# One exponential and one maximum instruction for two heads in neighbouring banks

**Profile.** One profiled execution on the slowest core, in us unless ns is written; L12 is line 12 of the kernel. 1 busy time (PEld: TensorE's weight loads), 2 busy tenths in 40 slices (PEclk: granted clock), 3 DMA queues, 4 the chain that ended last, 5 costly groups with the idle time before them and its releaser, 6 DMA issues. The chain is left out here.

```text
span 2113.7 us, 41178 instructions
## 1 busy us (share of the span) xinstructions
PE 1633.7 (77%) x15004; PEld 1086.7 (51%) x15013; DVE 1295.6 (61%) x2482; ACT 1062.3 (50%) x1732; POOL 529.9 (25%) x559
## 2 busy tenths in 40 slices
PE   6999849999827999940196899999399999716665
PEld 4767536666513444310185666766266777403443
DVE  6676227777353444779674566776266776338997
ACT  4878505666502223976421356666125666505665
POOL 1354430243420000009411001112200223233443
PEclk9999957999858999975598899999669999857888
DMA  2332246665240000000011444443334554220000
GB/s 66 94 97 74 83 92 124 147 153 145 84 141 0 0 0 0 0 0 0 20 40 38 81 85 84 80 88 59 77 87 124 137 139 118 85 75 11 20 24 26
DMA packets 243961, 147.96 MB, mean 70 GB/s; under 512 B 114128, under 2 KB 242896, under 8 KB 243792
## 3 DMA queue, kind: packets, MB, share of 16 engines
q1 hardware_dynamic: 243792, 145.65, 27.7%
HBM read 81.11 MB, written 64.49 MB: 69 GB/s over the span
## 5 line engine op out<-in xcount | busy, mean ns | idle before, releaser
L642 DVE TENSOR_REDUCE self_neg_max<-self_bank 128x2 f32<-128x512 f32 x256 | 158.9, 683 | 114.5 <-PE self_bank L429 114.2
L642 DVE TENSOR_REDUCE shared_neg_max<-shared_bank 128x2 f32<-128x512 f32 x256 | 160.2, 680 | 99.9 <-PE shared_bank L429 99.9
L642 DVE TENSOR_REDUCE cross_neg_max<-cross_bank 128x2 f32<-128x512 f32 x256 | 159.4, 682 | 79.1 <-PE cross_bank L429 79.0
L1538 PE MATMUL ffn_bank<-ffn_down_t,ffn_o_whole 128*128 128x256 f32 x384 | 85.5, 385 | 127.0 <-ACT ffn_o_whole L1527 123.8
L511 ACT ACTIVATE shared_probs<-shared_bank 128x512 f32<-128x512 f32 x256 | 133.5, 602 | 52.4 <-PE shared_bank L421 52.2
L511 ACT ACTIVATE cross_probs<-cross_bank 128x512 f32<-128x512 f32 x256 | 133.6, 600 | 50.7 <-PE cross_bank L421 50.3
L511 ACT ACTIVATE self_probs<-self_bank 128x512 f32<-128x512 f32 x256 | 135.0, 600 | 47.2 <-PE self_bank L421 46.3
L429 PE MATMUL cross_bank<-cross_rows 16*128 16x256 f32 x1024 | 142.8, 444 | 6.6 <-DMA cross_rows<-turned 6.6
L1538 PEld LDWEIGHTS ffn_bank<-ffn_down_t,ffn_o_whole 128*128 128x128 f32 x384 | 73.5, 193 | 139.4 <-issue 122.9
L429 PE MATMUL shared_bank<-shared_k_rows,shared_rows 16*128 16x256 f32 x1024 | 140.2, 433 | 3.0 <-DMA shared_rows<-shared_rows_turned 2.6
L421 PE MATMUL cross_bank<-cross_rows 17*128 17x256 f32 x1024 | 133.8, 409 | 10.1 <-ACT cross_probs L511 4.0
(11 more groups left out here) (256 smaller groups left out, 3872.1 us busy)
## 6 DMA issues: line engine op xcount, KB each, us to landing
phase_heads<-phase_heads_t SPq DMA_DIRECT2D x16, 512.0 KB, 2.9
turned<-cross_xc_t SPq DMA_DIRECT2D x16, 512.0 KB, 5.7
cross_rows<-turned SPq DMA_DIRECT2D x64, 128.0 KB, 4.2
cross_heads<-cross_heads_t SPq DMA_DIRECT2D x16, 512.0 KB, 4.9
self_rows_turned<-self_qk_t SPq DMA_DIRECT2D x16, 512.0 KB, 2.9
self_rows<-self_rows_turned SPq DMA_DIRECT2D x64, 128.0 KB, 4.3
shared_heads<-shared_heads_t SPq DMA_DIRECT2D x16, 512.0 KB, 2.9
x_all<-in__x_dram SPq DMA_DIRECT2D x16, 256.0 KB, 3.2
```

What stands on the lines that cost most here:

```text
L642: nc.vector.tensor_reduce(neg_max[:, u % 2, plain_head(i), :], bank("plain", u * H + i)[:, :].rearrange("p (t s) -> p t s", t=NT), AXX, AL ...
L1538: mm = nc.tensor.matmul(banks[4 * k + t][:, 0:D], o_whole[:, k, m, t * P:t * P + P], down_t[:, m, :], start=(m == 0), stop=(m == M - 1))
```

**Old kernel.**

| | before |
|---|---|
| median of 3 runs | 2123.72 us (2123.09 to 2132.91) |
| profiled execution | 2115.48 us, span 2113.7 us |
| TensorE busy | 1633.7 us (77%) |
| VectorE busy | 1295.6 us (61%) |
| ScalarE busy | 1062.3 us (50%) |
| maxima, 256 instructions in each of three stages | 159.4, 158.9, 160.2 us (cross, self, shared) |
| exponentials, 256 instructions in each of three stages | 133.6, 135.0, 133.5 us |

**Reference program.**

```python
def _L1_xattn_ref(x, context, Wq, Wkv, Wo):      # shared stage
    ...
    sim = jnp.einsum('bhnd,btd->bhnt', q, k)
    att = jax.nn.softmax(sim, axis=-1)
    y = jnp.einsum('bhnt,btd->bhnd', att, v)
    y = y.transpose(0, 2, 1, 3).reshape(b, n, d)
    return y @ Wo
...
x = _layernorm(x + _L0_attn_ref(x, ...))                        # phase
x = _layernorm(x + _L0_xattn_ref(x, ctx_1024, ctx_1024, ...))   # cross: 16 heads of 16 columns
x = _layernorm(x + _L0_ffn_ref(x, ...))                         # ffn
x = _layernorm(x + _L1_attn_ref(x, ...))                        # self: 16 heads of 16 columns
x = _layernorm(x + _L1_xattn_ref(x, ctx_1024, ...))             # shared: 16 query heads, one key and value head
x = _layernorm(x + _L1_ffn_ref(x, ...))                         # ternary
```

**Change tried.** All eight banks become one tensor, so that an access may run over two banks. The exponentials of heads h and h+1 are one instruction of 1024 columns where their two banks are neighbours, and the maxima of two plain heads likewise; it waits for both heads and raises its semaphore by two at its end. Where the first bank is the last of the eight, the two heads keep an instruction each.

```diff
@@ -197,7 +197,7 @@
         w_sb = {name: sb("w_" + name, [P, DT, w.shape[1]]) for name, w in weights.items() if name.startswith("w")}
         LOADS = len(weights) + (2 * DT - 1 if own else 0) + (8 if shared else 0)
 
-        banks = [stack.enter_context(nc.psum_tensor(f"{kind}_bank{i}", [P, 2 * S], F32)) for i in range(ring.size)]
+        banks = stack.enter_context(nc.psum_tensor(f"{kind}_banks", [P, ring.size, 2 * S], F32))
 
         weights_in, set_up, ones_ready = sem("weights_in"), sem("set_up"), sem("ones_ready")
         c_in = sem("c_in")
@@ -218,7 +218,12 @@
         base_ready, rstd_ready, normed = sem("base_ready"), sem("rstd_ready"), sem("normed")
 
         def bank(name, number):
-            return banks[ring.bank((name, number))]
+            return banks[:, ring.bank((name, number)), :]
+
+        def together(name, number):
+
+            at = ring.bank((name, number))
+            return [(0, banks[:, at:at + 2, :])] if at + 1 < ring.size else [(0, banks[:, at:at + 1, :]), (1, banks[:, 0:1, :])]
 
         def x_rows(u):
             return x_all[:, u * NT:u * NT + NT, :]
@@ -504,11 +509,14 @@
         @block.scalar
         def _(act):
             def exp(n, h):
-                act.wait_ge(scores_ready, n * H + h + 1)
+
                 half = h // 8
                 if h % 8 == 0:
                     wait(act, made[f"V{half}"], n)
-                nc.scalar.activation(probs[:, half, h % 8, :], bank("scores", n * H + h)[:, :], ACT.Exp, scale=exp_scale).then_inc(exp_done, 1)
+                for i, two in together("scores", n * H + h):
+                    count = two.shape[1]
+                    act.wait_ge(scores_ready, n * H + h + i + count)
+                    nc.scalar.activation(probs[:, half, h % 8 + i:h % 8 + i + count, :], two, ACT.Exp, scale=exp_scale).then_inc(exp_done, count)
 
             def move_values(u, half):
                 if own:
@@ -561,7 +569,7 @@
             act.wait_ge(set_up, 3)
             for n in range(FIRST, LAST + 1):
                 for h in range(H):
-                    if in_range(n):
+                    if h % 2 == 0 and in_range(n):
                         exp(n, h)
                     if h == 3 and in_range(n - 1):
                         move_values(n - 1, 1)
@@ -638,9 +646,11 @@
             def take_max(u, i):
                 if i == 0:
                     wait(dve, max_turned, u - 1)
-                dve.wait_ge(plain_ready, u * H + i + 1)
-                nc.vector.tensor_reduce(neg_max[:, u % 2, plain_head(i), :], bank("plain", u * H + i)[:, :].rearrange("p (t s) -> p t s", t=NT),
-                                        AXX, ALU.max, negate=True).then_inc(max_taken, 1)
+                for a, two in together("plain", u * H + i):
+                    count, h = two.shape[1], plain_head(i) + a
+                    dve.wait_ge(plain_ready, u * H + i + a + count)
+                    nc.vector.tensor_reduce(neg_max[:, u % 2, h:h + count, :], two.rearrange("p h (t s) -> p h t s", t=NT),
+                                            AXX, ALU.max, negate=True).then_inc(max_taken, count)
 
             def turn_max(u):
                 dve.wait_ge(max_taken, u * H + H)
@@ -700,7 +710,7 @@
                 if own and in_range(n):
                     take_v(n)
                 for i in range(H):
-                    if in_range(n + AHEAD):
+                    if i % 2 == 0 and in_range(n + AHEAD):
                         take_max(n + AHEAD, i)
                     if i == 5 and shared and in_range(n + 6):
                         turn_x(n + 6)
```

**After the run.** The kernel now needs 1.4% more time.

| | before | after |
|---|---|---|
| median | 2123.4 us (2120.98 to 2132.91, 4 runs) | 2156.19 us (2149.04 to 2162.5, 4 runs) |
| after / before | | 1.0145, 95% interval 1.0098 to 1.0192 |
| profiled execution | 2115.48 us, span 2113.7 us | 2152.76 us, span 2151.0 us |
| exponentials, instructions (cross, self, shared) | 256 each | 143, 144, 148 |
| maxima, instructions | 256 each | 141, 143, 144 |

A forecast was written before the change was run, and what follows sets the result against it. It took TensorE to bound the steady part; a mean delay of 0.3 us in about 154 quarters adds 46 us, the stage ends give back some 8 us: 2162 us, range 2122 to 2192.

The forecast's parts named there:

- What sets the pace: Steady part of the shared stage: TensorE busy 50.00 of 50 us, so shorter ScalarE (30) and VectorE (35) work saves nothing.
- The main cause: Behind two pairs of heads: the piece takes the first scores' bank, freed only when the merged exponential ends; TensorE stands still.
- The size of the delay: Piece in each quarter: starts 0.2 to 0.45 us later, mean 0.3; about 154 of 168 quarters, +46 us.
- The steps: In a quarter: merged exponential takes 1.02 us, starts 0 to 0.1 us later, ends at 1312.42 to 1312.52 instead of 1312.00.
- The gain at the ends: Ends of the stages, only scores or only maxima: ScalarE and VectorE set the pace; merged instructions give back some 8 us.
- The maxima: Merged maxima in the stages: their later release of banks falls under the piece and costs nothing.
- 1.13 for two: ScalarE: two single exponentials estimated at about 1.13 us, against 1.02 us for a merged one.

**Why the prediction was right.**

**What sets the pace.** The prediction said that TensorE sets it in the steady part, and that shorter work on ScalarE and VectorE saves nothing there. That held: with the exponentials single again and the maxima merged, VectorE's work in 150 us of the self stage was 100.58 us instead of 102.70, and TensorE's 149.93 instead of 149.92.

**The main cause.** It said that the piece (the job of TensorE behind two pairs of heads) takes the bank of the first head's scores, and that a merged exponential gives it back late. That is the cause of the measured loss. With every exponential and maximum as before the change, and only the first head's count withheld until the second exponential is done, a batch of the self stage took 20.24 us, against 20.33 with the change and 19.37 before; TensorE's busy time in the steady 150 us fell from 149.92 to 145.32 us, against 144.58, and the time between first and last exponentials rose by 24.1 of the change's 28.7 us. Its whole time was only 1.0089 of the time before (1.0060 to 1.0119), where the change has 1.0145: in its profiled execution some 10 us came back ahead of the first exponentials, at a higher granted clock. With the exponentials single again TensorE was busy for 149.93 us, and the kernel took 1.0019 of the time before (0.9985 to 1.0053). With exponentials merged only in the second pair of each quarter, whose banks no piece of that quarter waits for first, it was busy for 149.92.

**The size of the delay.** It said 0.2 to 0.45 us, less where the second pair starts late, 0.3 in the mean, 46 us in all. In the quarter with a single projection the piece came 0.36 us later. The steps held: the merged exponential took 1.02 us as estimated, and started 0.10 us later, as both heads' scores are waited for. Of 0.52 us that the bank came late, 0.16 fell into slack. But the mean was too large: over a steady batch of the self stage the four quarters lost 0.96 us, 0.24 each, and from a stage's first exponential to the first of its 15th batch the three stages took 225.7, 273.5 and 263.8 us (cross, self, shared) instead of 218.1, 264.3 and 250.5. That is 30.1 us, not 46: 0.20 us for each of the 150 quarters whose first two banks are neighbours by the kernel's order (the prediction counted about 154).

**The gain at the ends.** It gave 8 us back where only scores or only maxima run. The runs show no such gain. From the start of a stage to its first exponential, where the maxima run without exponentials, the times are 45.3, 54.3 and 54.2 us before and 44.9, 54.8 and 53.8 after. The last two batches, where scores run without maxima, took 24.1, 21.6 and 22.5 us before and 22.4, 21.6 and 24.0 after: cross gained 1.7 and shared lost 1.5. From the last exponential to the next stage it is 37.2, 22.9 and 36.6 before, 38.3, 22.0 and 36.9 after. So the mechanism was right, but that 2162 us was predicted and 2156 measured is in part luck: the loss was taken 16 us too large, a gain of 8 us that did not come took half of that back, and 8.4 us of the difference between the two profiled executions lie in stages that the change doesn't touch.

**The maxima.** It said that their later release costs nothing. With the maxima single and the exponentials merged the loss was the same, 1.0151 (1.0099 to 1.0203), and with the exponentials single and the maxima merged TensorE stood full in the self and shared stages. For the cross stage it stays open: from its first to its last exponential it took 254.5 us with single exponentials and merged maxima, 245.0 with the maxima of cross single too, and 241.6 before, one execution each.

**Why the merge has so little to give.** Four single exponentials in a row took 2.06 us of the timeline, each 0.60: they start (2.06 - 0.60) / 3 = 0.49 us apart and overlap by 0.11. Two end 1.09 us after the first's start, and a merged one 1.02 after its own, so 0.07 us a pair is all, not the 0.18 that the mean durations suggest (2 x 0.60 - 1.02), nor the 0.11 that the prediction had with 1.13 for two. The Trainium skill, page ScalarE: Activation LUTs, section What ACT_TABLE_LOAD costs, gives an overlap of about 93 ns for instructions in a row; the trace has it at about 110. The Trainium skill, page Advanced Engine Details and Errata, section TRN2 Errata, advises tiles of 512 or 1024 elements, as the memory bus is pipelined within a tile but not between instructions. The trace agrees that the larger tile saves something, 0.07 us a pair; the kernel became slower all the same.

**What to carry to other kernels.**

Before two instructions on a producer-consumer ring are merged, look up who waits for the first one's buffer: the merged instruction gives it back only at its end, which here cost 0.52 us at the release and 0.24 us a quarter in the steady self stage, while the saving was 0.07 us a pair on an engine that was busy for 92 of 150 us there. Count what instructions cost from their pitch in the timeline, not from the sum of their durations. A cheap way to test such a cause is to keep all instructions and only move the count.

**What was not expected of the hardware.**

In their profiled executions, the kernel with nothing merged and a late count was about 10 us faster than the kernel before in the stretches ahead of the first exponentials of self and shared, whose work the late count doesn't touch. The granted clock was higher there: 12 us of the self stage held 92 matmuls at a mean clock of 1.00, where the kernel before had 61 at 0.57, with TensorE busy for over 11.7 us in both. Why the clock rose earlier was not tried. So whole times of kernels that differ by some 10 us are better compared in steady windows at the same clock.
